# Row distances reach the scan lanes by way of a DRAM buffer, and the scan takes its boundary as its initial value

## The edit

Each of 4 batches is written from `dist` to a DRAM buffer in one transfer (three on SyncE's queue, one on ScalarE's), and read back by block in 4 transfers (two on SyncE's queue, two on GpSimd's), each into the 8 lanes of one block. A read waits for all four writes. A step waits only for the blocks that it needs. `Dall` loses its extra first column. The scan is 32 columns wide in place of 33 and takes its initial value from `R[:, t + 1, 0:1]`, where the shuffle now writes.

```diff
-        Dall = sb("Dall", [P, T, W + 1])
+        Dall = sb("Dall", [P, T, W])
+        lane_rows = nc.dram_tensor("lane_rows", [QB, 2 * B, HS, W], F32, kind="Internal").ap()
...
-        def send(eng, b, side, q, done):
-
-            eng.wait_ge(dst_r, 2 * b + side + 1)
-            lane = QUAD * b + SIDE * side + q
-            eng.dma_start(Dall[lane:lane + 1, LAG * q:LAG * q + HS, 1:W + 1],
-                          dist[HS * side:HS * side + HS, b, W * q:W * q + W]).then_inc(done, 16)
-
-        SENDS = {"sync": [(b, side, q) for b in range(3) for side in range(2) for q in range(2)],
-                 "pool": [(b, side, 2 + q) for b in range(3) for side in range(2) for q in range(2)] + [(3, 1, 3)],
-                 "act": [(3, 0, q) for q in range(QB)] + [(3, 1, q) for q in range(QB - 1)]}
+        def send(eng, b):
+
+            eng.wait_ge(dst_r, 2 * b + 2)
+            eng.dma_start(lane_rows[:, 2 * b:2 * b + 2, :, :].rearrange("q s r w -> (s r) q w"),
+                          dist[:, b, :].rearrange("p (q w) -> p q w", w=W)).then_inc(sent, 16)
+
+        def receive(eng, q):
+
+            eng.wait_ge(sent, 16 * B)
+            eng.wait_ge(dall_init, 1)
+            eng.dma_start(Dall[q::SIDE, LAG * q:LAG * q + HS, :], lane_rows[q, :, :, :]).then_inc(dall[q], 16)
...
-            sync.wait_ge(dall_init, 2)
-            for b, side, q in SENDS["sync"]:
-                send(sync, b, side, q, dall[0])
+            for b in range(B - 1):
+                send(sync, b)
+            receive(sync, 0)
+            receive(sync, 2)
...
-            pool.wait_ge(dall_init, 2)
-            for b, side, q in SENDS["pool"]:
-                send(pool, b, side, q, dall[1])
+            receive(pool, 1)
+            receive(pool, 3)
...
-            act.wait_ge(dall_init, 2)
-            for b, side, q in SENDS["act"]:
-                send(act, b, side, q, dall[2])
+            send(act, B - 1)
...
-            dve.wait_ge(dall_init, 1)
-            nc.vector.memset(Dall[:, :, 0:1], 0.0).then_inc(dall_init, 1)
...
-            nc.vector.memset(M[:, 0:LAG, 0:1], BIG).then_inc(ready0, 1)
+            nc.vector.memset(R[:, 1:LAG + 1, 0:1], BIG).then_inc(ready0, 1)
...
             for t in range(T):
-                if t == 0:
-                    for n, queue in enumerate(("sync", "pool", "act")):
-                        dve.wait_ge(dall[n], 16 * len(SENDS[queue]))
-                else:
+                if t:
                     dve.wait_ge(costs, t)
+                if t > LAG:
+                    dve.wait_ge(bound_r, t - LAG)
                 nc.vector.tensor_tensor(M[:, t, 1:W + 1], R[:, t, 1:W + 1], R[:, t, 0:W], ALU.min).then_inc(mrow, 1)
                 if t % 2:
                     diagonal(t // 2)
                 elif t:
                     lefts(t // 2 - 1)
-                dve.wait_ge(mrow, max(1, 2 * t))
-                nc.vector.tensor_tensor_scan(R[:, t + 1, :], M[:, t, :], Dall[:, t, :], BIG, ALU.min,
+                if t < LAG * QB and t % LAG == 0:
+                    dve.wait_ge(dall[t // LAG], 16)
+                if t >= LAG:
+                    dve.wait_ge(bound_r, t - LAG + 1)
+                dve.wait_ge(mrow, t + 1)
+                nc.vector.tensor_tensor_scan(R[:, t + 1, 1:W + 1], M[:, t, 1:W + 1], Dall[:, t, :], R[:, t + 1, 0:1], ALU.min,
                                              ALU.add).then_inc(costs, 1)
                 if t and t + 1 < T:
-                    nc.vector.stream_shuffle(M[:, t + 1, 0:1], R[:, t, W:W + 1], shift[1]).then_inc(mrow, 1)
+                    nc.vector.stream_shuffle(R[:, t + LAG, 0:1], R[:, t, W:W + 1], shift[1]).then_inc(bound_r, 1)
```

More of the change, by code:

```diff
@@ L218, in build_kernel @@
         rB = columns[:, 3 * TOK:4 * TOK]
-        assert 4 * TOK <= (W + 1) * T
+        assert 4 * TOK <= W * T
         bank = [ctx.enter_context(nc.psum_tensor(f"bank{i}", [P, 512], F32)) for i in range(8)]
@@ L225, in build_kernel @@
         c_in = [sem(f"c_in{b}") for b in range(B)]
-        dall, minus_r, xnT2_r = [sem("dall0"), sem("dall1"), sem("dall2")], sem("minus_r"), sem("xnT2_r")
+        sent, dall, minus_r, xnT2_r = sem("sent"), [sem(f"dall{q}") for q in range(QB)], sem("minus_r"), sem("xnT2_r")
         w_in, gates_in, small_in, late_in = sem("w_in"), sem("gates_in"), sem("small_in"), sem("late_in")
@@ L234, in build_kernel @@
             "xnT_ps", "xnT_r", "cT_ps", "cT_r", "sq_r", "ab_r", "d2_r", "dst_r"))
-        costs, mrow, diag_r, left_r, ends, cross, walk = (sem(n) for n in (
-            "costs", "mrow", "diag_r", "left_r", "ends", "cross", "walk"))
+        costs, mrow, bound_r, diag_r, left_r, ends, cross, walk = (sem(n) for n in (
+            "costs", "mrow", "bound_r", "diag_r", "left_r", "ends", "cross", "walk"))
         sel_r, flags_ps, roots_r, code_r, jumps_r, compose, through_r, tab_ps, own_u_r, v_ps, v_r, vb_r, span_ps, span_r = (
```

## The computation

```python
def _pairwise_euclidean(a, b):
    aa = jnp.sum(a * a, axis=-1)[:, None]
    bb = jnp.sum(b * b, axis=-1)[None, :]
    ab = a @ b.T
    return jnp.sqrt(jnp.maximum(aa + bb - 2.0 * ab, 0.0))

def _dtw_cost(D):
    row0 = jnp.cumsum(D[0])

    def row_step(prev_row, d_row):
        first = d_row[0] + prev_row[0]

        def col_step(left, inp):
            d_ij, up, diag = inp
            r = d_ij + jnp.minimum(jnp.minimum(up, left), diag)
            return (r, r)
        _, rest = lax.scan(col_step, first, (d_row[1:], prev_row[1:], prev_row[:-1]))
        row = jnp.concatenate([first[None], rest])
        return (row, row)
    _, rows = lax.scan(row_step, row0, D[1:])
    return jnp.concatenate([row0[None], rows], axis=0)
```

## The kernel as it stood

| what | us |
|---|---|
| time, median of 3 runs | 125.17 |
| time of the profiled execution | 125.91 |
| span of its slowest core (core 6) | 124.1 |
| the first distance transfer is issued (SyncE's queue) | 11.86 |
| the last square root of distances starts | 15.1 |
| VectorE has no more work of its own, and waits 11.23 us | 17.8 |
| first step of the loop over the rows starts | 29.02 |
| starts of two later steps | 50.44, 50.95 |
| the loop's last scan starts | 64.86 |
| DMA busy share in 12 to 15, 15 to 18 us | 0.11, 0.25 |
| DMA busy share in 18 to 21, 21 to 24, 24 to 27 us | 1.70, 1.61, 0.21 |

### One profiled run, no edit

How to read it: one execution, slowest core, us unless ns; L and a number is a source line. 1 busy time by engine, 2 the same in 40 slices (tenths; PEclk the granted TensorE clock), 3 DMA queues, 4 the chain that set the end, 5 groups by cost and what they waited for, 6 DMA issues and landing times.

```text
span 124.1 us, 2153 instructions; the slowest of 8 cores (118.2 to 124.1 us)
## 1 busy us (share of the span) xinstructions
PE 86.5 (70%) x582; PEld 62.5 (50%) x582; DVE 84.7 (68%) x552; ACT 60.9 (49%) x119; POOL 46.1 (37%) x91
## 2 busy tenths in 40 slices
PE   4869930300599989583448899588982786999980
PEld 4659920200497655242228699474631425555750
DVE  5766770006999999999999988777478076444331
ACT  1626504990281465999994000047295168444400
POOL 7675997120004850022200098104153034333630
PEclk9999965555559999999855559999998699999999
DMA  3987139938100000000000000000000000000004
GB/s 88 205 225 201 20 40 23 14 43 272 67 8 3 0 0 0 0 8 0 3 5 3 0 0 5 0 0 0 0 0 0 0 5 3 0 0 0 0 5 169
DMA packets 7856, 4.39 MB, mean 35 GB/s; under 512 B 2570, under 2 KB 7844, under 8 KB 7844
## 3 DMA queue, kind: packets, MB, share of 16 engines
q1 hardware_dynamic: 6292, 3.56, 14.4%
q10 hardware_dynamic: 1136, 0.58, 4.0%
q0 software_dynamic: 416, 0.11, 2.2%
HBM read 3.44 MB, written 0.52 MB: 32 GB/s over the span
## 4 chain that ended last, share of the span: by engine, by line
DVE 43%; PE 27%; DMA 12%; ACT 5%; issue 3%; ACTq 3%; POOLq 1%; POOL 1%; SPq 1%; DVEq 0%
DVE arena L1194 9%; PE bank L1013 9%; DMA Dall<-dist 8%; DVE arena L1203 7%; PE bank L981 6%; DMA xt<-x 5%; DVE arena L1200 4%; DVE DF L1173 4%; DVE LF L1178 4%; ACTq L306 3%; DVE junk L1272 2%; PE bank L783 2%; PE bank L1030 2%; PE bank L927 1%; ACT arena L721 1%
## 5 line engine op out<-in xcount | busy, mean ns | idle before, releaser
L1194 DVE TENSOR_TENSOR arena<-arena 128x32 f32<-128x32 f32 x70 | 14.3, 204 | 11.3 <-DMA Dall<-dist 11.2
L876 PE MATMUL bank<-DF,gather 128*128 128x128 f16 x64 | 11.2, 233 | 14.9 <-DVE LF L1178 14.9
L399 POOL TENSOR_TENSOR Dall<-turned,Dall 128x512 f16<-128x512 f32 x9 | 10.4, 1156 | 16.6 <-ACT Dall L728 14.5
L1013 PE MATMUL bank<-w,Dall 128*128 128x256 f16 x108 | 14.4, 289 | 2.7 <-POOL Dall L399 2.7
L876 PEld LDWEIGHTS bank<-DF,gather 128*128 128x128 f16 x64 | 6.6, 104 | 19.3 <-DVE DF L1173 15.7
L1200 DVE TENSOR_TENSOR_SCAN arena<-arena,Dall 128x33 f32<-128x33 f32 x70 | 15.3, 219 | 0.0
L981 PE MATMUL bank<-xT,w 128*128 128x512 f16 x54 | 13.2, 380 | 0.8 <-DVE xT L1316 0.5
L1013 PEld LDWEIGHTS bank<-w,Dall 128*128 128x128 f16 x108 | 10.4, 102 | 6.4 <-issue 3.8
L751 PE MATMUL bank<-ident,ones 128*128 128x128 f32 x60 | 12.2, 358 | 2.1 <-POOL ones L358 1.8
L1409 DVE TENSOR_TENSOR turned<-arena,bank 128x512 f32<-128x512 f32 x8 | 5.5, 687 | 11.3 <-ACT arena L721 5.5
L751 PEld LDWEIGHTS bank<-ident,ones 128*128 128x128 f32 x60 | 11.0, 262 | 2.8 <-POOL ones L358 1.8
(11 more groups left out here) (273 smaller groups left out, 210.9 us busy)
## 6 DMA issues: line engine op xcount, KB each, us to landing
w1f<-L_ffn_rW SPq DMA_DIRECT2D x2, 512.0 KB, 7.3
w2f<-L_ffn_rW SPq DMA_DIRECT2D x1, 1024.0 KB, 8.0
xt<-x SPq DMA_DIRECT2D x4, 128.0 KB, 4.6
ct<-ctx ACTq DMA_DIRECT2D x4, 128.0 KB, 4.8
out<-sq SPq DMA_DIRECT2D x2, 256.0 KB, 2.2
Dall<-dist POOLq DMA_DIRECT2D x13, 8.0 KB, 6.3
Dall<-dist SPq DMA_DIRECT2D x12, 8.0 KB, 6.5
w1f<-L_ffn_sW SPq DMA_DIRECT2D x1, 128.0 KB, 5.4
```

Source lines behind the costliest of these rows:

```text
L399: return nc.gpsimd.tensor_tensor(o, whole, high, ALU.subtract)
L876: mm = nc.tensor.matmul(pFlags[:, :, W * q:W * q + W], gather[:, kind, q, lanes_of], flags[:, rows, :], start=(n == 2 and kind == 0), stop ...
L1013: mm = nc.tensor.matmul(pY[k], halves[:, s % 3, a, S * k:S * k + S], w2[:, b, (s - 1) % NE, :], start=(s == 0 and k % 2 == 0 and (a, b) == ...
L1194: nc.vector.tensor_tensor(M[:, t, 1:W + 1], R[:, t, 1:W + 1], R[:, t, 0:W], ALU.min).then_inc(mrow, 1)
```

## Forecast, written ahead of the run

VectorE was taken to set the end: idle until the last distance transfer lands, then 70 dependent steps of about 0.50 us. The terms -5.5 + 4.2 + 3.8 - 0.1 = +2.4 us gave 127.6 us, range 123.0 to 130.8 us.

## Measured

Slower: a run takes 1.9% more time than it did.

The changed kernel takes 127.22 us (median of 4 runs, 126.81 to 127.97); the kernel before, on the same chip, takes 125.09 us (124.14 to 125.52). The ratio is 1.0188, with a 95% interval of 1.0109 to 1.0267: it is slower by about 2.1 us.

The account below looks back on a forecast made before the run.

Parts of the forecast that it names:

- The scan now fetches its initial value from memory: +4.2 us.: In the loop's scan: an operation with a scalar from memory takes 0.25 us against 0.19, 0.06 x 70 = +4.2 us.
- the 0.1 us that the narrower scan was to give back: In the loop's scan: the narrower scan was to give back 0.1 us in all.
- The scan's second wait, whose late one stands second: +3.8 us.: In the loop's scan: 0.07 us in 68 steps, +4.8 us, taken as 3.8 because the comparison may hide part.
- The loop starts 5.5 us earlier.: At the start: last write issued near 15.5 us, 4 to 5 us to land, 3 us read; loop starts near 23.5 us.
- Nothing changes behind the loop.: Behind the loop: nothing later can begin before the 70 steps; the sum held no term for this part.
- The strongest way to the other side: Start and loop: second wait wholly hidden, buffer's round trip only 7 us, giving 122.8 us; over 0.5% faster had chance 0.27.

## Review

### Why the prediction was right, and where its sizes were off

The forecast was 127.6 us and slower; measured were 127.22 us and a ratio of 1.0188 (1.0109 to 1.0267). The main cause of the slowdown is that the loop, a chain of 70 dependent steps, became 8.9 us longer (35.6 to 44.5), and that this is more than the 7.5 us by which it begins earlier. The scan in it starts later and lasts longer, 0.12 us a step together (0.499 to 0.617 us), which is 8.1 of the 8.9 us. With the new loop and the old transfers the kernel took 133.79 us against 125.74; with the new transfers and the old loop it took 121.0 us against 125.52.

- *The scan now fetches its initial value from memory: +4.2 us.* Right in size. The scan's median duration went from 0.219 to 0.284 us. With the second waits taken out, the loop took 39.9 us against 35.6 before: +4.3 us. The price had been read from two other operations of the same shape, one with a scalar from memory (0.25 us) and one with constants (0.19 us), and it held for the scan. No run changed the initial value alone, without the scan's width and the place of its rows; so the source of these 4.3 us is argued, and the 0.1 us that the narrower scan was to give back is not seen by itself.
- *The scan's second wait, whose late one stands second: +3.8 us.* Right in kind, a little low. I had taken off 1 us because the comparison between minimum and scan might hide part of it. It hid little: with one wait for each operation the loop was 4.6 us shorter (39.9 against 44.5) and the kernel took 123.59 us. Of this, 4.1 us is 0.059 us in each step; the rest is in pauses of up to 0.36 us in a few single steps, which the forecast did not have. With both waits kept and only their order changed, the loop was over 4 us shorter and the kernel took 123.88 us.
- *The loop starts 5.5 us earlier.* The mis-sized term: it was 7.5 us in the mean of the cores (26.8 to 19.3 us) and 7.9 us from slowest core to slowest core, from which the forecast was made. I had given the write 4 to 5 us because its packets stay at 128 bytes; it took 2.08 us. The read, issue and all, took 3.58 us, where I had 3. The 4 to 5 us was a guess that no row had priced. Small packets as such were not what made the old transfers slow: the write had 512 packets of 128 bytes. What did is open.
- *Nothing changes behind the loop.* It was not said in so many words, but the sum took it so, and the part behind the loop was 0.7 us longer in the mean of the cores (59.2 against 58.5). VectorE was busy there for 35.67 us in both. What differs is TensorE's granted clock. Before, two of the eight cores had a mean of 0.97 in that part and went through it in 57.0 us each, and six had 0.89 or 0.90 and took 58.4 to 60.0 us. After, all eight lay at 0.87 to 0.90. In the run with the waits reordered, two cores took 57.0 us again. With the old loop and the new transfers in rows of 132 bytes, the part took 58.9 us in the mean of the cores. So this is a second figure beside the cause, of the size of the spread between cores, and no run tells whether the change has a part in it.

The sum, in the mean of the cores: -7.5 + 4.3 + 4.6 + 0.7 = +2.1 us, as measured. The forecast's -5.5 + 4.2 + 3.8 - 0.1 came to +2.4 us: the start was underrated by 2.0 us, and the second wait (0.8 us) and the part behind the loop (0.7 us) nearly made up for it. The nearness of the total is partly luck. The sign rests on more, since both prices of the loop were read from the profile; but a gain of the start 2 us above the forecast would alone have left only 0.4 us of slowdown.

The strongest way to the other side, a second wait hidden behind the comparison and a quick trip through the buffer, came half true. The trip was even quicker than that, but the wait was not hidden. Had it been, the time would have been near 123.6 us, as with one wait for each operation.

### What to carry to other kernels

In a chain of short dependent steps, price each operation by its operand kinds and by its waits, times the number of steps: 0.06 us for what goes with a scalar from memory and 0.06 us for a late wait that stands second made up 8.1 of 8.9 us here, and outweighed a transfer that became 7.5 us better. Put the wait that ends last first, or count on one semaphore. When rows are gathered by way of DRAM, keep their length and their distance at the 128 bytes that worked, and measure the landing, not the bytes: the two parts of this change should have been taken apart, since the transfers alone made the kernel 4.5 us faster.

### What the runs showed of the hardware that was not expected

- The last write of 64 KB to DRAM in rows of 128 bytes landed in 2.1 to 2.7 us in the changed kernel, depending on the core; in touching rows of 132 bytes (66 KB) it took 9.5 to 11.7 us, with nothing moving from 21 to 24 us; in rows of 132 bytes that lie 256 bytes apart, 2.7 to 6.1 us. Most of the difference lies behind the last packet: 0.5 to 0.7 us from its end to the landing, 4.5 to 6.1 us, and 1.1 to 3.4 us. The Trainium skill, "DMA: Bandwidth & Descriptors", section "Specifications", says that below 512 bytes a transfer becomes a read-modify-write. Rows of 128 bytes lie below that, too, and were quick: by these runs the cost comes between 128 and 132 bytes, where the length of a row and the place where it begins change together.
- The 32 transfers between partitions were both slow and uneven. The longest landing lay between 6.6 and 11.2 us, depending on the core, and the first scan started anywhere from 23.9 to 29.7 us. By way of DRAM it lay between 17.9 and 21.3 us, and the longest landing was 4.1 us.
- A read was quick only where its rows touch on both sides. On GpSimd's queue a read of 64 KB from touching rows into touching rows took 3.2 to 4.1 us in rows of 128 bytes, and 3.4 to 4.2 us in rows of 132 bytes. With a gap of 4 bytes in the target it took 5.0 to 6.5 us, and with a gap of 124 bytes in the buffer 5.2 to 6.6 us. SyncE's two reads were 16 packets of 8192 or 8448 bytes without a gap and 1024 packets of 128 or 132 bytes with one.
- A satisfied wait ahead of a VectorE instruction cost next to nothing behind a late one (a step of 0.558 us with and without it) and about 0.06 us ahead of it (0.617 us).
